# Late x beside group 0's rows, smaller pieces, and rstd of two units on GpSimd

## The edit

Late x is loaded in the same 10 KB rows as two of group 0's pieces, and its last four blocks as a load of 256 KB still. The pieces with x have one block instead of two, with two pieces to a load. Group 1's blocks 36 to 43 are loaded for all its rows, and only blocks 44 to 63 by halves. GpSimd makes rstd and shift of units 0 and 1 from the variance, by a power and one Newton step; ScalarE's root and VectorE's chain of five for them go. Unit 0's turning, statistics and normalising stand at other pieces, normalising one chunk to a piece. From the second piece with x on, TensorE multiplies a piece's rests before the next piece's heads. The waits and places follow from this and are left out here.

```diff
-LATE_SIZES = [8, 8, 8, 4]
+LATE_SIZES = [4] * 7
+HALVES_FROM = 44
...
-WITH_X = [2] * 14
+WITH_X = [1] * 28
 FIRST = [2] * 14
-LOW_HALF = [4] * 7
-HIGH_HALF = [4] * 5 + [2] + [1] * 2
+SECOND = [2] * 4
+LOW_HALF = [4] * 5
+HIGH_HALF = [4] * 3 + [2] + [1] * 2
...
+SECOND_FROM = len(PIECES)
+PIECES += pieces_of((1,), LATE_FROM, SECOND, 0, C)
 LOW = len(PIECES)
-PIECES += pieces_of((1,), LATE_FROM, LOW_HALF, 0, PART)
+PIECES += pieces_of((1,), HALVES_FROM, LOW_HALF, 0, PART)
 HIGH = len(PIECES)
-PIECES += pieces_of((1,), LATE_FROM, HIGH_HALF, PART, C)
-LAST_OF = [LOW - 1, X_TO - 1]
+PIECES += pieces_of((1,), HALVES_FROM, HIGH_HALF, PART, C)
+LAST_OF = [SECOND_FROM - 1, LOW - 1]
...
-OWN_BEFORE = {0: 0, 3: 1}
-LATE_BEFORE = {9: 0, 12: 1, 15: 2, 18: 3}
-H_BEFORE = 7
-LOADS = []
-for n in range(len(PIECES)):
-    if n in OWN_BEFORE:
-        LOADS.append(("own", OWN_BEFORE[n]))
-    if n in LATE_BEFORE:
-        LOADS.append(("late", LATE_BEFORE[n]))
-    LOADS.append(("adj", n))
-AT = {load: i for i, load in enumerate(LOADS)}
-RINGED = [load for load in LOADS if load[0] == "adj" or load[0] == "late" and load[1] < len(LATE_SIZES) - 1]
+LOADS = [(("own", 0),), (("adj", 0),), (("adj", 1),), (("adj", 2),), (("own", 1),), (("adj", 3),), (("adj", 4),)]
+LOADS += [(("adj", n), ("adj", n + 1)) for n in range(X_FROM, X_TO, 2)]
+LOADS += [(("late", n), ("adj", X_TO + 2 * n), ("adj", X_TO + 2 * n + 1)) for n in range(len(LATE_SIZES) - 1)]
+LOADS += [(("late", len(LATE_SIZES) - 1),), (("adj", SECOND_FROM - 2), ("adj", SECOND_FROM - 1))]
+LOADS += [(("adj", n),) for n in range(SECOND_FROM, len(PIECES))]
+STEPS = [step for load in LOADS for step in load]
+AT = {step: i for i, step in enumerate(STEPS)}
+LOAD_OF = {step: n for n, load in enumerate(LOADS) for step in load}
+H_AFTER = LOAD_OF["adj", X_FROM + 2]
+LAST_X = ("late", len(LATE_SIZES) - 1)
+RINGED = [n for n, load in enumerate(LOADS) if load[-1][0] == "adj"]
...
-RESIDUAL_AT, LAY_AT = 9, 11
-COPY_AT = [LOW + 2, X_TO + 3]
-ROOT_AT = [LOW + 7, HIGH + 6]
-NORMALISE_AT = [LOW + 9, LOW + 10]
-VAR_AT = [LOW + 5, HIGH + 4]
-STD_AT = [LOW + 8, HIGH + 7]
+RESIDUAL_AT, LAY_AT = X_FROM + 8, X_FROM + 12
+COPY_AT = [SECOND_FROM + 2, LOW + 2]
+TURN_AT = [SECOND_FROM + 3, HIGH + 3]
+VAR_AT = [SECOND_FROM + 4, HIGH + 4]
+NORMALISE_AT = [SECOND_FROM + 7, SECOND_FROM + 8, SECOND_FROM + 9, SECOND_FROM + 10]
 LAST_T_AT = HIGH + 2
-TURN_AT = [LOW + 4, HIGH + 3]
...
+            def make_rstd_and_shift(u):
+                g, cs = UNITS[u][0], chunks_of(u)
+                done = 6 * u
+                pool.wait_ge(var_ready[u], VARS[u])
+                nc.gpsimd.tensor_scalar(var_eps[:, g, cs], mean_var[:, g, cs, 1], EPS, None,
+                                        ALU.add).then_inc(root_steps, 1)
+                pool.wait_ge(minus_half_ready, 1)
+                pool.wait_ge(root_steps, done + 1)
+                nc.gpsimd.tensor_tensor(root[:, g, cs], var_eps[:, g, cs], minus_half[:, cs],
+                                        ALU.pow).then_inc(root_steps, 1)
+                pool.wait_ge(root_steps, done + 2)
+                nc.gpsimd.tensor_tensor(square[:, g, cs], root[:, g, cs], root[:, g, cs],
+                                        ALU.mult).then_inc(root_steps, 1)
+                pool.wait_ge(root_steps, done + 3)
+                nc.gpsimd.tensor_tensor(error[:, g, cs], square[:, g, cs], var_eps[:, g, cs],
+                                        ALU.mult).then_inc(root_steps, 1)
+                pool.wait_ge(root_steps, done + 4)
+                nc.gpsimd.tensor_scalar(correction[:, g, cs], error[:, g, cs], -0.5, 1.5, ALU.mult,
+                                        ALU.add).then_inc(root_steps, 1)
+                nc.gpsimd.tensor_scalar(minus_means[:, g, cs], mean_var[:, g, cs, 0], -1.0, None,
+                                        ALU.mult).then_inc(root_steps, 1)
+                pool.wait_ge(root_steps, done + 6)
+                nc.gpsimd.tensor_tensor(rstd[:, g, cs], root[:, g, cs], correction[:, g, cs],
+                                        ALU.mult).then_inc(rstd_ready[u], 1)
+                pool.wait_ge(rstd_ready[u], 1)
+                nc.gpsimd.tensor_tensor(shift[:, g, cs], minus_means[:, g, cs], rstd[:, g, cs],
+                                        ALU.mult).then_inc(shift_ready[u], 1)
+            nc.gpsimd.memset(minus_half[:, :], -0.5).then_inc(minus_half_ready, 1)
...
+            for u in range(2):
+                make_rstd_and_shift(u)
...
-                    for u in range(2):
-                        if i == ROOT_AT[u]:
-                            make_half_std(u)
                     if i in NORMALISE_AT:
-                        at = NORMALISE_AT.index(i) * PART
-                        normalise(0, at, at + PART)
-
-                act.wait_ge(landed[load], 16)
+                        at = NORMALISE_AT.index(i)
+                        normalise(0, at, at + 1)
+                act.wait_ge(landed[LOAD_OF[step]], 16)
                 if what == "adj" and HEAD_OVER[i] >= 0:
 
                     act.wait_ge(piece_used, HEAD_OVER[i] + 1)
-                nc.scalar.copy(head_of(load), raw_of(load)).then_inc(head_ready, 1)
+                nc.scalar.copy(head_of(step), raw_of(step)).then_inc(head_ready, 1)
...
-                        if i == STD_AT[u]:
-                            make_rstd(u)
-                            make_shift(u)
...
+                rests_first = i > X_FROM
+                if rests_first:
+                    multiply_rests(i - 1)
                 multiply_heads(i)
-                if i > 0:
+                if i > 0 and not rests_first:
                     multiply_rests(i - 1)
```

More of the change, by code:

```diff
@@ L47, in pieces_of @@
         k += size
-    assert k in (OWN, LATE_FROM, DIRECT_FROM, KS)
+    assert k in (OWN, LATE_FROM, HALVES_FROM, DIRECT_FROM, KS)
     return pieces
@@ L75, in columns, with step_columns @@
     return x_columns(i) + blocks * len(gs) * (row_end - row) * P
-ENDS = np.cumsum([P * columns(i) for i in range(len(PIECES))]).tolist()
-DIRECT_ENDS = (ENDS[-1] + np.cumsum([P * P * blocks for _, _, blocks in DIRECTS])).tolist()
-OWN_BEFORE = {0: 0, 3: 1}
-LATE_BEFORE = {9: 0, 12: 1, 15: 2, 18: 3}
-H_BEFORE = 7
-LOADS = []
-for n in range(len(PIECES)):
-    if n in OWN_BEFORE:
-        LOADS.append(("own", OWN_BEFORE[n]))
-    if n in LATE_BEFORE:
-        LOADS.append(("late", LATE_BEFORE[n]))
-    LOADS.append(("adj", n))
-AT = {load: i for i, load in enumerate(LOADS)}
-RINGED = [load for load in LOADS if load[0] == "adj" or load[0] == "late" and load[1] < len(LATE_SIZES) - 1]
+def step_columns(step):
+    what, n = step
+    if what == "own":
+        return OWN_SIZES[n] * F
+    return LATE_SIZES[n] * F if what == "late" else columns(n)
+LOADS = [(("own", 0),), (("adj", 0),), (("adj", 1),), (("adj", 2),), (("own", 1),), (("adj", 3),), (("adj", 4),)]
[9 more added lines that the diff above has]
+RINGED = [n for n, load in enumerate(LOADS) if load[-1][0] == "adj"]
+DRAM_ENDS = dict(zip(RINGED, np.cumsum([P * sum(map(step_columns, LOADS[n])) for n in RINGED]).tolist()))
+DIRECT_ENDS = (DRAM_ENDS[RINGED[-1]] + np.cumsum([P * P * blocks for _, _, blocks in DIRECTS])).tolist()
 def around(sizes, ring_columns):
@@ L106, in around @@
     return places, over
-RAW_PLACE, RAW_OVER = around([columns(i) if what == "adj" else LATE_SIZES[i] * F for what, i in RINGED], RAW_COLUMNS)
+RAW_PLACE, RAW_OVER = around([sum(map(step_columns, LOADS[n])) for n in RINGED], RAW_COLUMNS)
 RAW_PLACE = dict(zip(RINGED, RAW_PLACE))
-RAW_NEEDS = {load: AT[RINGED[over]] + 1 if over >= 0 else 0 for load, over in zip(RINGED, RAW_OVER)}
+RAW_NEEDS = {n: AT[LOADS[RINGED[over]][-1]] + 1 for n, over in zip(RINGED, RAW_OVER) if over >= 0}
 HEAD_PLACE, HEAD_OVER = around([columns(i) for i in range(len(PIECES))], HEAD_COLUMNS)
 REST_PLACE, REST_OVER = around([columns(i) for i in range(len(PIECES))], REST_COLUMNS)
-RESIDUAL_AT, LAY_AT = 9, 11
-COPY_AT = [LOW + 2, X_TO + 3]
-ROOT_AT = [LOW + 7, HIGH + 6]
-NORMALISE_AT = [LOW + 9, LOW + 10]
-VAR_AT = [LOW + 5, HIGH + 4]
-STD_AT = [LOW + 8, HIGH + 7]
+RESIDUAL_AT, LAY_AT = X_FROM + 8, X_FROM + 12
[3 more added lines that the diff above has]
+NORMALISE_AT = [SECOND_FROM + 7, SECOND_FROM + 8, SECOND_FROM + 9, SECOND_FROM + 10]
 LAST_T_AT = HIGH + 2
-TURN_AT = [LOW + 4, HIGH + 3]
 UNITS = [(0, 0, C), (1, 0, PART), (1, PART, C)]
@@ L169, in build @@
         ratio = sbuf("ratio", [P, G, C])
+        minus_half = sbuf("minus_half", [P, C])
+        var_eps = sbuf("var_eps", [P, G, C])
+        root = sbuf("root", [P, G, C])
+        square = sbuf("square", [P, G, C])
+        error = sbuf("error", [P, G, C])
+        correction = sbuf("correction", [P, G, C])
+        minus_means = sbuf("minus_means", [P, G, C])
         std = sbuf("std", [P, G, C])
@@ L176, in build @@
         rows_chunk = [psum("rows_2"), psum("rows_3")]
-        landed = {load: sem(f"{load[0]}_landed_{load[1]}") for load in LOADS}
```

(93 more changed lines are left out.)

## What the kernel has to compute

```python
def _layernorm(x, axis=-1, eps=1e-05):
    m = jnp.mean(x, axis=axis, keepdims=True)
    v = jnp.var(x, axis=axis, keepdims=True)
    return (x - m) / jnp.sqrt(v + eps)

def reference(x, adj, L0_gnn_h):        # x, h: 8192 x 128; adj: 8192 x 8192; all float32
    y = (1.0 - 0.1) * (adj @ x) + 0.1 * L0_gnn_h
    return _layernorm(x + y, axis=-1)
```

## Baseline

| what | value |
|---|---|
| time, median of 3 runs | 135.32 us (134.41 to 135.49) |
| profiled execution: time | 135.15 us |
| profiled execution: span, slowest core (all cores) | 133.4 us (131.5 to 133.4) |
| busy: PE, DVE, ACT, POOL | 104.6, 89.8, 75.8, 1.1 us |
| mean rate of the loads | 292 GB/s over the span |
| ScalarE's casts (line 335), 48 of them | 65.4 us busy |
| VectorE's rests (line 428), 48 of them | 77.4 us busy |
| chain that ended last: DMA, PE, ACT, DVE | 54%, 17%, 12%, 9% |

### Its profile

The page is one execution under the profiler, slowest core; times in us unless marked ns, Lnnn a source line. Parts: engine busy times, 40 slices in busy tenths (PEclk is TensorE's granted clock), DMA queues, the critical chain, the costliest instruction groups (busy, mean ns, idle before and its releaser), DMA issues.

```text
span 133.4 us, 1357 instructions; the slowest of 8 cores (131.5 to 133.4 us)
## 1 busy us (share of the span) xinstructions
PE 104.6 (78%) x488; PEld 84.1 (63%) x488; DVE 89.8 (67%) x90; ACT 75.8 (57%) x69; POOL 1.1 (1%) x9
## 2 busy tenths in 40 slices
PE   0058679579375999898849878999999899979860
PEld 0035558367154788575537656888887699969860
DVE  0233638377165999496947488958976678988862
ACT  4162555480629485666465747395757657788321
POOL 3000000000000000000000000000000000000000
PEclk9999999977997799999986999999999999999999
DMA  3999999999999999999999999999999999993011
GB/s 88 166 318 253 305 349 346 339 330 346 301 365 335 324 328 326 343 325 327 348 348 323 317 349 351 316 315 348 337 333 334 319 306 326 342 319 133 3 44 39
DMA packets 8790, 38.88 MB, mean 292 GB/s; under 512 B 976, under 2 KB 1744, under 8 KB 6608
## 3 DMA queue, kind: packets, MB, share of 16 engines
q1 hardware_dynamic: 8784, 38.80, 89.6%
HBM read 38.27 MB, written 0.52 MB: 291 GB/s over the span
## 4 chain that ended last, share of the span: by engine, by line
DMA 54%; PE 17%; ACT 12%; DVE 9%; issue 4%; SPq 2%; DVEq 0%; ACTq 0%
DMA raw<-adj 54%; PE acc L483 15%; ACT head L335 11%; DVE rest L428 6%; SPq L257 2%; PE rows L534 1%; ACT normed L310 1%; DVE stats L365 1%; DVE rstd L399 0%; DVE std L394 0%; DVE ratio L389 0%; DVE mean_var L370 0%; ACT normed L345 0%; PE tail L483 0%; DVE centered L446 0%
## 5 line engine op out<-in xcount | busy, mean ns | idle before, releaser
L428 DVE TENSOR_TENSOR rest<-raw,head 128x1024 fp32r<-128x1024 f32 (+4 forms) x48 | 77.4, 1634 | 34.3 <-ACT head L335 27.0
L335 ACT CAST head<-raw 128x1024 fp32r<-128x1024 f32 (+4 forms) x48 | 65.4, 1380 | 44.3 <-DMA raw<-adj 30.4
L483 PE MATMUL acc<-head 128*128 128x512 f32 x56 | 18.0, 449 | 12.2 <-ACT head L335 12.2
L483 PEld LDWEIGHTS acc<-head 128*128 128x128 f32 x56 | 10.8, 205 | 17.5 <-ACT head L335 15.8
L483 PE MATMUL acc<-head,rest 128*128 128x512 f32 x56 | 18.8, 420 | 0.0
L483 PE MATMUL acc<-rest,head 128*128 128x512 f32 x56 | 18.2, 408 | 0.0
L483 PE MATMUL acc<-head,own_head 128*128 128x512 f32 x16 | 7.3, 545 | 10.6 <-ACT head L335 10.6
L483 PE MATMUL tail<-head,late_head 128*128 128x256 f32 x52 | 13.7, 295 | 1.2 <-ACT head L335 1.1
L483 PEld LDWEIGHTS acc<-head,rest 128*128 128x128 f32 x56 | 11.7, 209 | 2.7
L483 PE MATMUL tail<-head,late_rest 128*128 128x256 f32 x52 | 13.1, 283 | 0.0
L483 PEld LDWEIGHTS acc<-rest,head 128*128 128x128 f32 x56 | 11.3, 201 | 2.6
(11 more groups left out here) (55 smaller groups left out, 56.1 us busy)
## 6 DMA issues: line engine op xcount, KB each, us to landing
raw<-adj SPq DMA_DIRECT2D x14, 1152.0 KB, 19.3
raw<-adj SPq DMA_DIRECT2D x28, 512.0 KB, 19.3
raw<-adj SPq DMA_DIRECT2D x3, 1024.0 KB, 14.1
raw<-x_late SPq DMA_DIRECT2D x3, 512.0 KB, 18.2
own<-x_own SPq DMA_DIRECT2D x2, 256.0 KB, 7.4
residual<-h SPq DMA_DIRECT2D x1, 512.0 KB, 23.4
last_x<-x_late SPq DMA_DIRECT2D x1, 256.0 KB, 21.5
raw<-adj SPq DMA_DIRECT2D x1, 256.0 KB, 18.4
```

The source lines that it names most:

```text
L335: nc.scalar.copy(head_of(load), raw_of(load)).then_inc(head_ready, 1)
L428: nc.vector.tensor_tensor(rest_of(load), raw_of(load), head_of(load).bitcast(fp32), ALU.subtract).then_inc(rest_ready, 1)
L483: last = nc.tensor.matmul(bank, x_part(i, first + j), ring[:, at + cols.start:at + cols.stop], start=opens, stop=closes and ends)
```

## Timing with the edit

Change in run time: +0.77%.

| | before | changed |
|---|---|---|
| time, median of 20 runs | 135.20 us (134.41 to 136.36) | 136.21 us (135.01 to 138.30) |
| ratio to before, 95% interval | | 1.0077 (1.0052 to 1.0102) |
| profiled execution: time; span of the slowest core | 135.15; 133.4 us | 135.94; 133.5 us |
| span of all cores | 131.5 to 133.4 us | 131.6 to 133.5 us |
| busy DVE, ACT, POOL | 89.8, 75.8, 1.1 us | 90.3, 76.2, 7.7 us |

A forecast was written before the change was run, and what follows sets the result against it. Bound by loads almost to the end, then VectorE and ScalarE. Savings of 1.9 us, 0.6 us and part of 1.6 us, less perhaps 0.4 us and the stream end's limit, gave about 2.2 us: 133.2 us, from 131.8 to 135.3.

The forecast's parts named there:

- The stream ends where it did, about 121 us: Loads: the change moves the same bytes, so their stream should end within 0.5 us of before, about 121 us.
- Layout, finer pieces and order buy little: Loads and TensorE: 10 KB rows, finer pieces and rests-heads order should buy little, as the ring keeps the queue full.
- GpSimd takes over both chains, so VectorE wins 1.9 us and ScalarE its 0.6 us of waiting: Root chains of units 0 and 1: moving them to GpSimd should save VectorE 1.9 us and ScalarE's wait 0.6 us.
- The sum: 1.9 us, 0.6 us and part of 1.6 us, less perhaps 0.4 us and the stream end's limit: about 2.2 us.
- Unit 0's normalising moves to where ScalarE has idle time between landings: ScalarE's casts: normalising four chunks several pieces earlier, in idle time between landings, should save part of 1.6 us.
- A gain of about 2.2 us: Whole kernel: the net saving forecast from the chains, ScalarE's wait and the normalising, after deductions, about 2.2 us.
- What follows the last split stays at 7 us: Kernel end: the time from VectorE's last split to the last store should stay at 7 us.
- The strongest other side: GpSimd's eight steps take 5 us or more a unit, ScalarE stands, end 2 us later, 137 us; slower-by-over-1% chance 0.11.
- the stated range: Whole kernel: the time was to lie from 131.8 to 135.3 us, with 133.2 us predicted.
- the class within 1%: Whole kernel: the outcome that the time changes by no more than 1% either way, given chance 0.29.

## Review

### Why the prediction was wrong

**Main cause.** The changed kernel is 0.8% slower because ScalarE, in the middle of its casts, stands 2.73 us on each of the eight cores for the shift that GpSimd makes for unit 0, where it had stood at most 0.98 us for VectorE's. TensorE runs out of work meanwhile (busy for 4.46 of the 6 us from 112 to 118 us on core 0), then multiplies without a gap and is late: unit 1's statistics, which need its result, start 1.1 to 4.1 us later than before, by core (at 125.23 instead of 122.40 us on core 0, where a stretch at half clock makes 1.5 us of it). Behind them most of that is won back: from there to the last normalising it takes 5.8 us instead of 8.3 on core 0, since the splits are done by then and VectorE's second chain is gone. Four results bear the cause out.

- With the same GpSimd steps and the same loads, but the four chunks of unit 0 normalised after ScalarE's last cast, the kernel took 130.94 us against 133.21 us before on the same chip, ratio 0.983 (0.978 to 0.988). That took the four chunks out of the casts along with the wait.
- With the chunks left among the casts but two pieces later, the wait was 0 to 1.68 us by core, in the mean 0.70 us, and the kernel took 132.59 us. On the same chip it took 133.68 us with the wait at 2.73 us (the changed kernel with three unused operations of GpSimd at its start).
- With the change, but the chain back on ScalarE and VectorE, the wait was 0.48 to 1.32 us and the kernel took 133.15 us, on that chip too. The mean span of its cores was 129.17 us, against 130.37 with the wait at 2.73 us and 128.89 with the chunks two pieces later.
- GpSimd's chain alone, put into the kernel before, gave waits of 1.7 to 3.8 us and made that kernel 1.55% slower (0.98 to 2.21%).

That the wait weighs more than the chunks is argued from rows and was not measured alone: a cast with a chunk takes 1.29 us, while a piece of 512 KB at 321 GB/s takes some 1.6 us to land (an estimate from these numbers), so chunks alone would not hold up the casts.

**Why GpSimd's shift was late.** Unit 0's eight steps took 4.9 us, though with VectorE idle the same steps take 3.1 us. An operation of GpSimd that begins while VectorE runs a subtraction with both operands in SBUF ends only after that subtraction: three such pairs ended at 112.06 and 112.10, 113.66 and 113.73, 115.22 and 115.28 us. Each dependent step can meet another subtraction, of 1.2 us each. With VectorE made to stand meanwhile, the first three steps fell from 1.12, 1.78 and 0.36 to 0.25, 1.04 and 0.20 us, with the loads as fast as ever; calling the same operations once at the start changed nothing. The Trainium skill has this rule in "SBUF — State Buffer", section "Who interferes with whom": a VectorE instruction with two SBUF inputs contends with a GpSimd instruction that reads SBUF, and the one issued later is blocked. By that rule the traces agree, as far as GpSimd is the one that waits. The other direction was not seen: a subtraction that began in the midst of GpSimd's power was not held up.

Contention is not all of the wait. With VectorE standing, and so a chain of 3.1 us, ScalarE still stood 0.65 to 0.97 us for the shift. The rows also say why the wait was 2.73 us everywhere: ScalarE's standing left VectorE without work, only then did GpSimd's steps run at 0.2 us each, and so the wait ended itself.

Point by point:

- *The stream ends where it did, about 121 us.* Right: 321 GB/s from 100 to 120 us and a DMA share of 0.11 from 120 to 127 us, against 324 and 0.18 before.
- *Layout, finer pieces and order buy little.* Not measured alone. With all of the change but GpSimd's part the ratio was 1.003 (0.9997 to 1.0062), so with the normalising placed as in the change they brought nothing that can be measured.
- *GpSimd takes over both chains, so VectorE wins 1.9 us and ScalarE its 0.6 us of waiting.* This step failed. VectorE's two chains went, but it idled 2.90 us for ScalarE instead, and its busy time rose from 89.8 to 90.3 us; ScalarE's wait did not go from 0.62 us to nothing but to 2.73 us. The sum had no term for the length of GpSimd's chain, which was 4.9 us, nor did it compare it with the three pieces that lie between unit 0's variance and its first normalised chunk.
- *Unit 0's normalising moves to where ScalarE has idle time between landings.* Wrong in effect: the first chunk stood 2.73 us too early for its shift, and behind it no cast waited for a landing any more. The other three then stood among casts that were already late, 0.35 us each.
- *A gain of about 2.2 us.* It did not come: the kernel lost 1.0 us. Without the wait, and with the four chunks behind the last cast, the gain was 2.3 us (133.21 to 130.94 us), but that is another placing than the sum was made for, and its parts (VectorE's 1.9 us, the normalising out of the casts, the layout) were not told apart. The agreement with 2.2 us does not confirm the sum.
- *What follows the last split stays at 7 us.* Right: from the end of the last split to the end of the span 7.0 us before (126.44 to 133.4) and 6.9 us after (126.63 to 133.5).
- *The strongest other side: eight dependent steps take 5 us or more while VectorE streams, ScalarE stands before its casts, 137 us.* The mechanism is the one that happened, with 4.9 us; the size was half of what it named, 1.0 us and not 2. ScalarE's standing before its casts did it; at unit 2, where it was busy with unit 1's chunks, some 0.1 us was lost (1.33 us from unit 2's last variance to the last normalising, against 1.21 before). The outcome lies outside the stated range, in the class within 1%, which had 0.29; slower by over 1% had 0.11. No row of the trace before had a duration for any of the eight steps, and an unknown term with that effect deserved more than that.

### What to carry to other kernels

Work moved to an engine that is idle is not free: its latency counts where another engine, in order, asks for the result. Before moving a chain, count its dependent steps, price each by the worst it can meet (here 0.2 us for most of them alone, up to 1.27 us beside a VectorE operation with two SBUF inputs), and put the instruction that needs the result behind work that doesn't. When the engine that asks is the one that feeds the others, a consumer that stands a little too early holds up all of them, while one moved into a later idle stretch can be free: here four instructions moved from among the casts to behind the last one made some 2.5% (ratios to the kernel before of 1.0077 and 0.983, on two chips).

### What the runs showed of the hardware

- GpSimd beside VectorE: an add on 128x4 took 0.24 us alone and 1.12 us beside a subtraction, a product 0.20 us and up to 1.27 us. No slowing was seen the other way: VectorE's subtraction of 128x1024 took 1.19 to 1.23 us beside them, and one that began at 110.83 us, in the midst of GpSimd's power (109.75 to 111.54), took 1.23 us. The power itself had begun inside the subtraction before, and ended 0.90 us after that one's end (110.64 us), not with it.
- GpSimd's power took 1.04 us on 128x4 with VectorE idle, as the very first call at 2 us too, and 0.73 us on 128x2 with its start beside the end of a short subtraction. No first call of add, power or product was slow (0.24, 1.04 and 0.20 us). By "GPSIMD Engine Reference" of the Trainium skill, section "Instruction dispatch", the first call to a freshly loaded kernel of GpSimd costs some 6 us more; no run here shows that for these operations.
- TensorE's clock fell to 0.50 at 118 us after it had been busy for only 4.46 of 6 us (112 to 118), and was back at full level at 122 us; in the kernel before, with 5.95 of the same 6 us busy, it stayed at 1.00. On the seven other cores it stayed at 1.00 until 127 us after stretches as thin (3.98 to 4.56 of 6 us), so whether the gap brought the fall on core 0 is not shown.
